# Table building, layer norm and the first projection of a graph network in one block

## Chip, cores and metric

The kernel runs on one core of one Trainium2 chip. The metric is the device time of one execution in microseconds (us), from the first to the last instruction of the program and the little that lies around it; lower is better. The time of a kernel is the median of its runs.

## What is computed

Four layers are applied to node features `x` of 3125 nodes by 256 features, each behind a layer norm and added back to `x`: a graph attention network of two attention layers, a mixture of experts, a second graph attention, and a second mixture of experts. Only the first lines matter here. There are 53125 edges (`src`, `dst`), sorted by `dst`.

```python
def gat_layer(h, W, a_src, a_dst, src, dst, concat):
    hp = (h @ W.T).reshape(n, nh, nf)
    e = (hp[src] * a_src).sum(-1) + (hp[dst] * a_dst).sum(-1)
    e = jnp.where(e > 0, e, 0.2 * e)
    ex = jnp.exp(e - e_max[dst])            # e_max: largest e of each dst
    alpha = ex / (e_sum[dst] + 1e-16)       # e_sum: sum of ex of each dst
    out = segment_sum(hp[src] * alpha[..., None], dst)

x = x + gat(layernorm(x))     # two gat_layers: 4 heads of 64, then 1 head of 256
x = x + ffn0(layernorm(x))
x = x + gnn1(layernorm(x))
x = x + ffn1(layernorm(x))
```

## The kernel before

Nodes are cut into 25 windows of 125 (`W`, `NW`; `NV` is 26, with one window of padding). `xcur` holds `x` as [125 partitions, 26 windows, 256], `z` the normed features in the same shape. The work is a chain of stages, each a block in which every engine has its own program; engines meet at the end of a block, and a stage leaves through `phase` (line 77), which lets GpSimd clear the stage's semaphores in one more small block.

**Tables of tiles** (lines 144 to 346). SyncE loads the two rows of tile ends (`ends`) and the whole of `x` on one semaphore, `s_in` (lines 203, 204). VectorE waits for all three (line 266), works out in which window every tile of edges starts (lines 267 to 282), lets TensorE spread the result over partitions (`p_b`), counts (lines 286 to 297) and signals `s_tb`, at which GpSimd gathers the edge rows `er` (line 231). From `er` VectorE builds gates and codes (lines 303 to 330), signals `s_rows`; TensorE turns them (line 249 and on), VectorE copies the turned tables out (lines 334 to 339) and signals `s_cols`. SyncE stores `gate_tab` and `code_tab` after `s_rows`, and `srcs_tab` (240 KB in runs of 40 bytes) after `s_cols`, and waits for all three stores.

**First projection** (lines 1507 and on, for `l = 0`). A small block clears `amat` on VectorE and loads the attention vectors into it with eight column loads on SyncE. Then `project` (line 392) loads the weights, multiplies the attention vectors into them (`p_a`), and runs the layer norm on VectorE: statistics of 26 windows (`norm_stats`, line 356), moments with a square root on ScalarE (`norm_moments`), then 26 applications (`norm_apply`, line 378). Only then the windows go through: VectorE copies a window of `z` to `win` (line 464), TensorE turns it (line 496), ScalarE copies the turned window out of PSUM (`features`, line 446), TensorE multiplies by 264 columns (`product`, `p_o`), and VectorE copies 260 columns into one of two row buffers `rows` and 4 into `dwin` (lines 1552, 1553). SyncE stores each row buffer with a transfer of its own to `row_tab0` (line 431); a row buffer is filled again when its store has landed. SyncE, VectorE and GpSimd thus keep this order: tables, then norm, then windows.

**Edges of layer 0** (`edges`, line 521) follows. For each of 48 batches GpSimd issues 10 gathers of rows of `row_tab0` (line 611), three batches ahead; TensorE, VectorE and ScalarE work on them. The second attention layer (`l = 1`) uses `project` in the same way as `l = 0`, without a norm.

Of the kernel before, what the change touches and what calls it, by code (L numbers as in the profile page):

```python
# [19 lines left out]
F32 = mybir.dt.float32  # L20
I32 = mybir.dt.int32
ALU = mybir.AluOpType
ACT = mybir.ActivationFunctionType
# [37 lines left out]
def build(nc, t):  # L61
    with ExitStack() as top:
# [35 lines left out]
        row_tab = [nc.dram_tensor(f"row_tab{l}", (NV * W, ATT[l]["ROW"]), F32).ap() for l in range(3)]  # L98
# [44 lines left out]

        with phase() as ph:
            def ps(name, shape):
                return ph.enter_context(nc.psum_tensor(name, shape, F32))
# [34 lines left out]
            p_b = ps("p_b", [PQ, 2, 512])  # L181
            p_t = [ps(f"p_t{k}", [W, 512]) for k in range(3)]
            p_w = ps("p_w", [1, 512])
            p_h = ps("p_h", [8, 512])
# [14 lines left out]
            @block.sync  # L199
            def _(sp):  # L200

                for k in range(2):
                    sp.dma_start(ends_i[0:1, k, :], t["ends"][k:k + 1, :]).then_inc(s_in, 16)
                sp.dma_start(xcur[:, 0:NW, :], t["x"].rearrange("(w p) d -> p w d", p=W)).then_inc(s_in, 16)
                sp.wait_ge(s_rows, 1)
                sp.dma_start(gate_tab.rearrange("(c p) e -> p c e", p=PQ), gate[:]).then_inc(s_out, 16)
                sp.dma_start(code_tab.rearrange("(c p s) e -> p c s e", p=PQ, s=S), dco[:]).then_inc(s_out, 16)
                sp.wait_ge(s_cols, 1)
                sp.dma_start(srcs_tab.rearrange("n p g -> p n g"),
                             srcp[:].rearrange("p (n g) -> p n g", g=G)).then_inc(s_out, 16)  # L210
                sp.wait_ge(s_out, 16 * 3)

# [23 lines left out]
            @block.tensor  # L236
            def _(pe):
                pe.wait_ge(s_const, 6)
                pe.wait_ge(s_stair, 1)
                for k in range(2):  # L240
                    last = mm(p_b[:, k, 0:NT2], ones[0:1, 0:PQ], stair[0:1, k, :], start=True, stop=True)
                last.then_inc(s_bc, 1)
# [10 lines left out]
                last.then_inc(s_tr, 1)  # L253
                pe.wait_ge(s_hf, 1)
# [4 lines left out]

            @block.vector  # L260
            def _(dve):
                v.memset(xcur[:, NW, :], 0.0)
# [38 lines left out]
                vd(v.tensor_scalar(w125[:], wb[:], float(W), None, ALU.mult))  # L301
                dve.wait_ge(s_er, 16 * PC * S)
# [35 lines left out]
                v.tensor_copy(wtab[:], p_w[:, 0:NGRP])  # L338
                v.tensor_copy(hrow[:, 1:NGRP + 1], p_h[:, 0:NGRP])
# [6 lines left out]
                v.tensor_copy(hfirst[:], p_b[:, 0, 0:PC])  # L346


        def norm_stats(dve, src, s_var, s_std):
            with dve.Fori(0, 2) as i:  # L350
                for w in range(NV // 2):
                    window_stats(src, i * (NV // 2) + w)
            norm_moments(dve, s_var, s_std)

        def window_stats(src, w):
            v.bn_stats(stats[:, bass.ds(w, 1), :].rearrange("p a b -> p (a b)"),
                       src[:, bass.ds(w, 1), :].rearrange("p a b -> p (a b)"))

        def norm_moments(dve, s_var, s_std):
            v.drain()  # L360

            v.tensor_tensor(mean[:], stats[:, :, 1], stats[:, :, 4], ALU.add)
            v.tensor_tensor(lt[0][:], stats[:, :, 1], stats[:, :, 4], ALU.subtract)
            vd(v.tensor_tensor(lt[1][:], stats[:, :, 2], stats[:, :, 5], ALU.add))
            v.tensor_scalar(mean[:], mean[:], 0.5, None, ALU.mult)
            vd(v.tensor_scalar(lt[2][:], lt[0][:], 0.25, None, ALU.mult))
            vd(v.tensor_tensor(lt[0][:], lt[0][:], lt[2][:], ALU.mult))
            vd(v.tensor_scalar(lt[1][:], lt[1][:], 1.0 / D, EPS, ALU.mult, ALU.add))
            v.tensor_tensor(lt[0][:], lt[0][:], lt[1][:], ALU.add)
            v.drain().then_inc(s_var, 1)  # L370
            dve.wait_ge(s_std, 1)
            vd(v.reciprocal(rstd[:], lt[2][:]))

        def norm_apply(dve, src, dst):
            with dve.Fori(0, 2) as i:
                for k in range(NV // 2):
                    w = i * (NV // 2) + k
                    v.tensor_scalar(dst[:, bass.ds(w, 1), :].rearrange("p a b -> p (a b)"),
                                    src[:, bass.ds(w, 1), :].rearrange("p a b -> p (a b)"),
                                    mean[:, bass.ds(w, 1)], rstd[:, bass.ds(w, 1)],  # L380
                                    ALU.subtract, ALU.mult)
            v.drain()

        def norm_sqrt(act, s_var, s_std):
            act.wait_ge(s_var, 1)
            a.activation(lt[2][:], lt[0][:], ACT.Sqrt).then_inc(s_std, 1)
# [649 lines left out]
        def split_rows(sp, out_of, in_of, signal):  # L1036

            for lo, hi in ((0, 112), (112, W)):
                sp.dma_start(out_of(lo, hi), in_of(lo, hi)).then_inc(signal, 16)  # L1039

# [467 lines left out]
        with ExitStack() as gat:  # L1508
            for l in range(2):
                H, RW = ATT[l]["H"], D + 2 * ATT[l]["H"]  # L1510
                src = z if l == 0 else None
                with phase() as ph:
                    wnat = sb(f"wnat{l}", [128, KC, D], F32, ph)
                    wts = sb(f"wts{l}", [128, KC, RW], F32, ph)
                    amat = sb(f"amat{l}", [128, KC, 2 * H], F32, ph)
                    rows = [sb(f"grow{l}_{k}", [W, D + H], F32, ph) for k in range(2)]
                    p_a = ph.enter_context(nc.psum_tensor(f"p_a{l}", [128, 512], F32))
                    s_pa, s_am, s_ld2 = sem(f"s_pa{l}"), sem(f"s_am{l}"), sem(f"s_al{l}")

                    def dve_first(dve, s_load, s_wts, _):  # L1520
                        dve.wait_ge(s_pa, 1)
                        v.tensor_copy(wts[:, :, D:RW], p_a[:, 0:KC * 2 * H].rearrange("p (c h) -> p c h", c=KC))
                        v.drain().then_inc(s_wts, 1)

                    def pe_first(pe, _):
                        for ci in range(KC):
                            for co in range(KC):
                                last = mm(p_a[:, ci * 2 * H:(ci + 1) * 2 * H], wnat[:, co, ci * 128:(ci + 1) * 128],
                                          amat[:, co, :], start=co == 0, stop=co == KC - 1)
                        last.then_inc(s_pa, 1)  # L1530

                    with nc.Block() as pre:
                        @pre.vector
                        def _(dve):
                            v.memset(amat[:], 0.0)
                            v.drain().then_inc(s_am, 1)

                        @pre.sync
                        def _(sp):
                            sp.wait_ge(s_am, 1)  # L1540
                            n = 0
                            for k, nm in enumerate(("src", "dst")):
                                for h in range(H):
                                    for o in range(h * (D // H), (h + 1) * (D // H), min(128, D // H)):
                                        m = min(128, D // H)
                                        sp.dma_start(amat[o % 128:o % 128 + m, o // 128, k * H + h:k * H + h + 1],
                                                     t[f"a{l}_{nm}"][o:o + m, :]).then_inc(s_ld2, 16)
                                        n += 1
                            sp.wait_ge(s_ld2, 16 * n)

                    def emit(j, k, p):
                        v.tensor_copy(rows[k][:], p[0:W, 0:D + H])
                        return v.tensor_copy(dwin[:, bass.ds(j, 1), 0:H].rearrange("p a b -> p (a b)"),
                                             p[0:W, D + H:RW])

                    project(f"p{l}_", z, RW,
                            [(wnat[:], t[f"W{l}"].rearrange("(c p) i -> p c i", p=128)),
                             (wts[:, :, 0:D], t[f"WT{l}"].rearrange("(c p) o -> p c o", p=128))], wts, emit,
                            norm=l == 0, dve_first=dve_first, pe_first=pe_first, rows=rows, row_dram=row_tab[l])
# [116 lines left out]
```

## Time and profile before

| | us |
|---|---|
| median of 3 runs | 3640.46 (3640.1 to 3650.29) |
| the profiled execution | 3658.15 |
| its span, first to last instruction | 3656.4 |
| tables, norm and first projection, up to the first load of `edges` | 178.45 |

| engine | busy us | share of the span |
|---|---|---|
| TensorE, matmul | 2623.6 | 72% |
| VectorE | 2145.1 | 59% |
| GpSimd | 1675.8 | 46% |
| ScalarE | 1204.5 | 33% |

The shares are means over stages that have different limits. No engine is busy for the whole span, and each stage has to be read by itself. The stretch that the change touches is the first 178 us.

### The profile page before, as it was taken

What the parts mean: (1) busy time and instruction counts of PE and PEld (TensorE: products, weight loads), DVE (VectorE), ACT (ScalarE), POOL (GpSimd) and SP (SyncE); (2) the same over time, 40 slices, a digit from 0 to 9 for tenths busy, and PEclk for the clock granted to TensorE, in tenths of its full rate; (3) what the DMA queues carried; (4) which work ended last, traced back from release to release, by engine and by line L of the source; (5) the groups of instructions that cost most, each with busy time, mean ns of one, the idle gap of its engine ahead of it and who ended that gap; (6) DMA issues with size and microseconds to landing.
All of it is one profiled execution on the core that took longest, in us unless ns stands there. A gap on an engine that the chain in (4) does not pass through costs nothing. (4 is left out here: it accounts for less than half of the span.)

```text
span 3656.4 us, 57467 instructions
## 1 busy us (share of the span) xinstructions
PE 2623.6 (72%) x12416; PEld 2110.0 (58%) x12417; DVE 2145.1 (59%) x5019; ACT 1204.5 (33%) x2753; POOL 1675.8 (46%) x1709
## 2 busy tenths in 40 slices
PE   0468888874487878853899085888888835499994
PEld 0256666653365666643899043666666624499993
DVE  2467776765477766766322745888888866611113
ACT  0133333321233433321133015565556411033331
POOL 0077777750377777710354006777777500022220
PEclk9966777777777777775799587888888866599997
DMA  2166666630366656504466427777877502255555
GB/s 54 42 160 155 157 161 156 156 99 17 108 155 157 153 154 158 147 23 150 140 211 200 89 70 207 228 227 223 230 226 222 172 3 108 80 168 187 179 181 153
DMA packets 211660, 536.40 MB, mean 147 GB/s; under 512 B 61559, under 2 KB 102108, under 8 KB 203411
## 3 DMA queue, kind: packets, MB, share of 16 engines
q0 software_dynamic: 96192, 284.94, 30.0%
q1 hardware_dynamic: 115027, 250.08, 21.8%
q10 hardware_dynamic: 384, 0.76, 0.1%
q8 instruction: 18, 0.29, 0.0%
q14 instruction: 39, 0.32, 0.0%
HBM read 495.45 MB, written 40.19 MB: 146 GB/s over the span
## 5 line engine op out<-in xcount | busy, mean ns | idle before, releaser
L611 POOL DMA_INDIRECT e_rowbuf<-row_tab,e_idx x1440 | 1432.7, 995 | 957.7 <-DMA e_gates<-gate_tab 490.6
L128 PE MATMUL e_p_z<-e_rowbuf,e_hot 125*126 125x264 f32 (+2 forms) x2880 | 927.4, 478 | 23.0 <-DVE e_rowbuf L877 17.0
L128 PEld LDWEIGHTS e_p_z<-e_rowbuf,e_hot 125*126 125x126 f32 x2880 | 645.2, 234 | 176.9 <-issue 41.2
L128 PE MATMUL e_p_q<-z,e_codet 125*125 x960 | 318.8, 494 | 75.7 <-issue 58.2
L683 ACT ACTIVATE e_zb<-e_p_z 30x264 f32<-30x264 f32 (+1 forms) x480 | 175.0, 379 | 524.1 <-PE e_p_z L128 521.0
L1382 ACT ACTIVATE x_ht<-x_p_h,x_pack 128x128 f32<-128x128 f32 x704 | 201.3, 369 | 438.4 <-PE x_p_h L128 438.4
L128 PEld LDWEIGHTS x_p_h<-x_xt,x_pack 128*128 128x128 f32 x2816 | 337.7, 194 | 6.0
L128 PE MATMUL x_p_h<-x_xt,x_pack 128*128 128x128 f32 x2816 | 338.1, 277 | 0.0
L128 PE MATMUL x_p_y<-x_w,x_ht 128*128 x1408 | 323.4, 379 | 0.0
L128 PEld LDWEIGHTS e_p_q<-z,e_codet 125*125 125x125 f32 x960 | 228.1, 248 | 137.2 <-issue 89.5
L128 PEld LDWEIGHTS e_p_q<-dwin,e_codet 125*125 125x125 f32 x1920 | 261.3, 219 | 77.2 <-issue 73.8
L1303 POOL DMA_INDIRECT y_tab<-x_yb,x_home x120 | 119.5, 996 | 395.0 <-DVE x_yb L1410 391.7
L128 PE MATMUL e_p_q<-dwin,e_codet 125*125 x1920 | 262.9, 270 | 48.2 <-issue 28.6
L806 DVE TENSOR_TENSOR acc<-acc,e_p_z 126x264 f32 (+1 forms) x480 | 198.8, 414 | 150.6 <-ACT e_zb L683 135.1
L798 DVE TENSOR_SCALAR e_hot<-e_p_iota,mcode 125x126 f32<-125x126 f32 x960 | 282.6, 337 | 0.0
L877 DVE TENSOR_TENSOR e_rowbuf<-e_rowbuf,e_p_turn 125x1024 f32<-125x1024 f32 x192 | 275.9, 1478 | 0.8 <-ACT e_p_turn L650 0.8
L128 PEld LDWEIGHTS x_p_y<-x_w,x_ht 128*128 128x128 f32 x1408 | 258.3, 190 | 30.2
L750 PE MATMUL e_p_turn<-ident,e_sc 125*20 125x125 f32 (+2 forms) x288 | 71.8, 343 | 251.0 <-DVE e_sc L850 166.8
L626 ACT ACTIVATE e_codet<-e_codet,iota_neg 125x1250 f32<-125x1250 f32 x144 | 191.9, 1333 | 119.9 <-DMA e_codet<-code_tab 68.6
L750 PEld LDWEIGHTS e_p_turn<-ident,e_sc 125*20 125x20 f32 (+2 forms) x288 | 23.1, 102 | 319.5 <-issue 315.7
L1410 DVE TENSOR_TENSOR x_yb<-x_p_y,x_b 128x256 f32<-128x256 f32 x120 | 50.9, 424 | 256.0 <-PE x_p_y L128 256.0
L628 ACT ACTIVATE e_codet<-e_codet,ones 125x1250 f32<-125x1250 f32 x144 | 192.7, 1338 | 4.7
(281 smaller groups left out, 3066.9 us busy)
## 6 DMA issues: line engine op xcount, KB each, us to landing
e_codet<-code_tab SPq DMA_DIRECT2D x144, 610.4 KB
x_pack<-in_pack SPq DMA_DIRECT2D x56, 1030.0 KB, 5.2
x_pack<-in_pack SPq DMA_DIRECT2D x64, 516.0 KB, 3.6
e_rowbuf<-row_tab,e_idx POOLq DMA_INDIRECT x1440, 5.4
x_got<-y_tab SPq DMA_DIRECT2D x20, 560.0 KB
x_w<-in_w SPq DMA_DIRECT2D x16, 512.0 KB, 9.5
x_w<-in_w SPq DMA_DIRECT2D x8, 1024.0 KB, 12.7
row_tab<-kv SPq DMA_DIRECT2D x26, 250.0 KB
```

What stands on the lines that cost most here:

```text
L128: return nc.tensor.matmul(*args, **kw)
L611: g.indirect_dma_start(out=rowbuf[k][:, q, 0:ATT[l]["ROW"]], out_offset=None, in_=row_tab[l], in_offset=bass.IndirectOffsetOnAxis(ap=idx[k ...
L626: a.activation(codet[k][:], codet[k][:], ACT.Abs, bias=iota_neg[0:W, :]).then_inc(s_far, 1)
L628: a.activation(codet[k][:], codet[k][:], ACT.Relu, scale=-1.0, bias=ones[0:W, 0:1]).then_inc(s_codet, 1)
L683: a.activation(zb[k][96:W + 1, g, :], p_z[g % NZ][96:W + 1, 0:RW], ACT.Copy).then_inc(s_zb, 1)
L750: last = nc.tensor.transpose(p_sc[:, k * W:(k + 1) * W], sc[:, k, :], ident[0:W, 0:W])
L798: v.tensor_scalar(hot[k][:, q, :], p_iota[0:W, 0:W + 1], mcode[:, q % S, bass.ds(n * GG + q // S, 1)], None, ALU.is_equal).then_inc(s_hot, 1)
L806: v.tensor_tensor(into, into, zb[k % KZ][:, g, :] if dots else p_z[g % NZ][:, 0:RW], ALU.add).then_inc(s_acc, 1)
L877: v.tensor_tensor(rows, rows, weight.unsqueeze(3).to_broadcast([W, part.stop - part.start, H, D // H]), ALU.mult).then_inc(s_wv, 1)
L1303: g.indirect_dma_start(out=y_tab[f], in_=yb[k][:], in_offset=None, out_offset=bass.IndirectOffsetOnAxis(ap=home[:, b:b + 1], axis=0)).then ...
L1382: a.activation(ht[k % 2][:, j, :], p_h[k % 2][:, j, :], ACT.Relu if f == 0 else ACT.Gelu, bias=pack[k][:, cf["ob"] + j:cf["ob"] + j + 1]). ...
L1410: v.tensor_tensor(yb[k][:], p_y[k % 2][:, 0:D], b2[:, bass.ds(ex, 1), :].rearrange("p a m -> p (a m)"), ALU.add).then_inc(s_ys, 1)
```

## The change

The first projection moves into the block of the tables; the second keeps `project`. In the new block:

- `x` is loaded in five pieces of five windows, each split into 112 and 13 partitions (`split_rows`), with a semaphore for each piece; VectorE's first wait is for the tile ends alone.
- ScalarE issues the loads of weights and attention vectors. TensorE multiplies them together (`columns`) behind the spreading of the tile ends.
- VectorE computes the 25 windows' statistics and the moments behind `s_tb` and ahead of its wait for `er`, and `shift`, which is minus mean times reciprocal deviation.
- ScalarE applies the norm (`normal`, Identity with `scale` and `bias` from SBUF), copies the turned windows out and copies all 264 product columns into one buffer `rows` of 25 windows (`emit`); VectorE has no part in the loop over windows.
- TensorE runs turn and product for 25 windows, with the turning of the tables behind window 17. There is one PSUM bank for turned windows (`p_tr`) and two for products; `p_w` and `p_h` share a bank.
- SyncE stores the rows in five stores of five windows, each split in two, behind the store of `srcs_tab`. `dwin` is filled by one copy at the end. `row_tab0` has 3125 rows rather than 3250.
- `norm_stats`, `norm_moments`, `norm_sqrt` and `split_rows` move up in the file; two of them take a range.

```diff
+        def gat_rows(l, ph, p_tr, p_o, s_src, evict):
+            rows = sb(name + "rows", [W, NW, RW], F32, ph)
+            def load(act):
+                act.dma_start(wnat[:], ...).then_inc(s_wld, 16)
+                act.dma_start(wts[:, :, 0:D], ...).then_inc(s_wld, 16)
+                act.wait_ge(s_am, 1)
...
+            def turn(pe, j):
+                pe.wait_ge(s_src, j + 1)
+                if j > 0:
+                    pe.wait_ge(s_feat, j)
+                for c in range(KC):
+                    last = nc.tensor.transpose(p_tr[:, c * 128:c * 128 + W], z[:, j, c * 128:(c + 1) * 128],
+                                               ident[0:W, 0:W])
+                last.then_inc(s_turn, 1)
+            def product(pe, j):
...
+                pe.wait_ge(s_feat, j + 1)
+                if j >= 2:
+                    pe.wait_ge(s_emit, j - 1)
+                for c in range(KC):
+                    last = mm(p_o[j % 2][0:W, 0:RW], tr[j % 2][:, c, 0:W], wts[:, c, :], start=c == 0, stop=c == KC - 1)
+                last.then_inc(s_prod, 1)
...
+            def emit(act, j):
+                act.wait_ge(s_prod, j + 1)
+                a.activation(rows[:, j, :], p_o[j % 2][0:W, 0:RW], ACT.Copy).then_inc(s_emit, 1)
+            def store(sp, c):
+                sp.wait_ge(s_emit, 5 * c + 5)
+                split_rows(sp, lambda lo, hi: table[lo:hi, 5 * c:5 * c + 5, :],
+                           lambda lo, hi: rows[lo:hi, 5 * c:5 * c + 5, 0:D + H], s_row)
...
-                sp.dma_start(xcur[:, 0:NW, :], t["x"].rearrange("(w p) d -> p w d", p=W)).then_inc(s_in, 16)
+                for c in range(NW // 5):
+                    split_rows(sp, lambda lo, hi: xcur[lo:hi, 5 * c:5 * c + 5, :],
+                               lambda lo, hi: x_rows[lo:hi, 5 * c:5 * c + 5, :], s_x[c])
...
+                for c in range(NW // 5):
+                    store(sp, c)
                 sp.wait_ge(s_out, 16 * 3)
+                stored(sp)
...
+                columns(pe)
+                turn(pe, 0)
+                for j in range(NW):
+                    if j + 1 < NW:
+                        turn(pe, j + 1)
+                    product(pe, j)
+                    if j == 17:
+                        turn_tables(pe)
...
+            @block.scalar
+            def _(act):
+                load(act)
+                norm_sqrt(act, s_var, s_std, 0, NW)
+                def normal(j):
+                    a.activation(z[:, j, :], xcur[:, j, :], ACT.Identity, scale=rstd[:, j:j + 1],
+                                 bias=shift[:, j:j + 1]).then_inc(s_norm, 1)
+                act.wait_ge(s_shift, 1)
+                normal(0)
+                normal(1)
+                features(act, 0)
+                for j in range(NW):
+                    if j + 2 < NW:
+                        normal(j + 2)
+                    if j + 1 < NW:
+                        features(act, j + 1)
+                    emit(act, j)
...
-                dve.wait_ge(s_in, 48)
+                dve.wait_ge(s_in, 32)
...
                 vd(v.tensor_scalar(w125[:], wb[:], float(W), None, ALU.mult))
+                columns_kept(dve)
+                for c in range(NW // 5):
+                    dve.wait_ge(s_x[c], 32)
+                    for w in range(5 * c, 5 * c + 5):
+                        v.bn_stats(stats[:, w, :], xcur[:, w, :])
+                norm_moments(dve, s_var, s_std, 0, NW)
+                vd(v.tensor_tensor(shift[:], mean[:, 0:NW], rstd[:, 0:NW], ALU.mult))
+                v.tensor_scalar(shift[:], shift[:], -1.0, None, ALU.mult).then_inc(s_shift, 1)
                 dve.wait_ge(s_er, 16 * PC * S)
```

## Rows read from the trace of the kernel before

**Rows 1.** Busy time by stretch (us): engines, granted clock, DMA share, GB/s.
```profile
10.00:20.00 10.00, 0.00 (x0) 0.00 (x0) 0.00 (x0) 0.00 (x0) 0.00 (x0) 1.00 0.34 121
...
69.00:77.00 8.00, 0.35 (x2) 0.27 (x2) 0.48 (x3) 0.00 (x0) 0.00 (x0) 1.00 1.21 30
...
120.00:170.00 50.00, 31.91 (x142) 20.46 (x141) 16.34 (x69) 8.79 (x23) 0.00 (x0) 1.00 0.20 61
```

**Rows 2.** Timeline of the tables: start us, us, engine, line, operation, idle before.
```profile
1.48 0.28 SPq L204 DMA_DIRECT2D xcur<-in_x  x1
...
30.24 0.15 DVE L267 TENSOR_SCALAR iota_neg<-iota_col 128x1 f32<-128x1 f32 x1 [28.31 <-DMA xcur<-in_x]
...
42.38 0.16 DVE L298 TENSOR_TENSOR wb<-wlow,bnum 120x2 f32<-120x2 f32 x1
...
49.56 0.69 DVE L303 CAST er<-er_i 120x1024 f32<-120x1024 int32 x1 [5.79 <-DMA er_i<-in_edges,tb_i]
...
61.54 0.56 PE L249 MATMUL p_t<-ident,mco 120*125 120x120 f32 x1 [25.14 <-DVEq L330]
...
66.13 0.66 DVE L334 COPY mcode<-p_t 125x480 f32<-125x480 f32 x1 [3.97 <-PE p_h L128]
...
68.59 0.42 SPq L209 DMA_DIRECT2D srcs_tab<-srcp  x1
```

**Rows 3.** Timeline of norm and first projection, up to the edges' first load.
```profile
94.54 8.59 DVE L356 BATCH_NORM_STATS2 stats<-xcur  x26 [0.43 <-issue]
...
105.95 8.48 DVE L378 TENSOR_SCALAR z<-xcur,mean,rstd  x26 [0.39 <-issue]
...
116.69 1.97 PE L128 MATMUL p_p_o<-wts,p_tr 128*125 128x264 f32 x4
...
122.30 1.06 PE L128 MATMUL p_p_o<-wts,p_tr 128*125 128x264 f32 x4
...
123.41 1.05 PE L128 MATMUL p_p_o<-wts,p_tr 128*125 128x264 f32 x4
...
178.45 0.30 SPq L593 DMA_DIRECT2D e_codet<-code_tab  x1
```

**Rows 4.** Waits of SyncE's DMA queue, 0 to 200 us: total us, times, longest.
```profile
SPq L80 <- DMA srcs_tab<-srcp: 10.8, 1, 10.8
...
SPq L435 <- DMA row_tab<-grow: 3.2, 1, 3.2
```

**Rows 5.** Waits of all engines, 0 to 200 us.
```profile
DVE grow L1552 <- DMA row_tab<-grow: 33.8, 24, 1.7
```

**Rows 6.** Groups by line, whole span: shapes, count, busy us, mean ns, idle before.
```profile
L626 ACT ACTIVATE e_codet<-e_codet,iota_neg 125x1250 f32<-125x1250 f32 x144 | 191.9, 1333 | 119.9 <-DMA e_codet<-code_tab 68.6 <-ACT e_zb L683 46.3 <-issue 5.0
...
L633 ACT ACTIVATE e_hot<-iota_row,mcode 125x126 f32<-125x126 f32 x480 | 161.7, 390 | 0.0
...
L681 ACT ACTIVATE e_zb<-e_p_z 126x272 f32<-126x272 f32 x240 | 94.8, 395 | 80.6 <-PE e_p_z L128 80.4
...
L446 ACT ACTIVATE p_tr<-p_p_tr 128x250 f32<-128x250 f32 x52 | 19.9, 382 | 131.0 <-PE p_p_o L128 78.3 <-PE p_p_tr L496 52.6
```

**Rows 7.** Stretches of the last stage, columns as in Rows 1: split loads, then split stores.
```profile
3626.00:3628.00 2.00, 0.00 (x0) 0.00 (x0) 1.93 (x5) 0.00 (x0) 0.00 (x0) 0.50 1.14 224
...
3652.00:3654.00 2.00, 0.00 (x0) 0.00 (x0) 0.00 (x0) 0.00 (x0) 0.00 (x0) 0.50 0.94 290
```

**Rows 8.** GpSimd in the edges of layer 0: first and last gather, its waits.
```profile
187.44 0.97 POOL L611 DMA_INDIRECT e_rowbuf<-row_tab,e_idx  x1 [139.76 <-DMA e_gates<-gate_tab]
...
792.04 0.94 POOL L611 DMA_INDIRECT e_rowbuf<-row_tab,e_idx  x1 [0.30 <-issue]
...
POOL e_rowbuf L611 <- issue: 105.2, 345, 0.3
```

**Rows 9.** Two stretches of the edges of layer 0, columns as in Rows 1.
```profile
300.00:400.00 100.00, 84.97 (x331) 64.45 (x331) 71.18 (x181) 36.98 (x68) 75.93 (x80) 0.68 0.62 156
400.00:500.00 100.00, 82.60 (x370) 62.05 (x368) 73.05 (x189) 39.86 (x77) 75.92 (x80) 0.78 0.63 160
```

More of the change, by code:

```diff
@@ L97, in build @@
         srcs_tab = nc.dram_tensor("srcs_tab", (NB, 128, G), I32).ap()
-        row_tab = [nc.dram_tensor(f"row_tab{l}", (NV * W, ATT[l]["ROW"]), F32).ap() for l in range(3)]
+        row_tab = [nc.dram_tensor(f"row_tab{l}", (N if l == 0 else NV * W, ATT[l]["ROW"]), F32).ap() for l in range(3)]
         head_tab = [nc.dram_tensor(f"head_tab{l}", (NGRP, D + 2 * ATT[l]["H"]), F32).ap() for l in range(3)]
@@ L141, in over, with norm_stats, window_stats, norm_moments @@
                 step(n, n % K, n // K)
+        def norm_stats(dve, src, s_var, s_std):
+            with dve.Fori(0, 2) as i:
+                for w in range(NV // 2):
+                    window_stats(src, i * (NV // 2) + w)
+            norm_moments(dve, s_var, s_std)
+        def window_stats(src, w):
+            v.bn_stats(stats[:, bass.ds(w, 1), :].rearrange("p a b -> p (a b)"),
+                       src[:, bass.ds(w, 1), :].rearrange("p a b -> p (a b)"))
+        def norm_moments(dve, s_var, s_std, lo=0, hi=NV, turn=1):
+            at = slice(lo, hi)
+            v.drain()
+            v.tensor_tensor(mean[:, at], stats[:, at, 1], stats[:, at, 4], ALU.add)
+            v.tensor_tensor(lt[0][:, at], stats[:, at, 1], stats[:, at, 4], ALU.subtract)
+            vd(v.tensor_tensor(lt[1][:, at], stats[:, at, 2], stats[:, at, 5], ALU.add))
+            v.tensor_scalar(mean[:, at], mean[:, at], 0.5, None, ALU.mult)
+            vd(v.tensor_scalar(lt[2][:, at], lt[0][:, at], 0.25, None, ALU.mult))
+            vd(v.tensor_tensor(lt[0][:, at], lt[0][:, at], lt[2][:, at], ALU.mult))
+            vd(v.tensor_scalar(lt[1][:, at], lt[1][:, at], 1.0 / D, EPS, ALU.mult, ALU.add))
+            v.tensor_tensor(lt[0][:, at], lt[0][:, at], lt[1][:, at], ALU.add)
+            v.drain().then_inc(s_var, 1)
+            dve.wait_ge(s_std, turn)
+            vd(v.reciprocal(rstd[:, at], lt[2][:, at]))
@@ new lines, in norm_apply @@
+        def norm_apply(dve, src, dst):
+            with dve.Fori(0, 2) as i:
+                for k in range(NV // 2):
+                    w = i * (NV // 2) + k
+                    v.tensor_scalar(dst[:, bass.ds(w, 1), :].rearrange("p a b -> p (a b)"),
+                                    src[:, bass.ds(w, 1), :].rearrange("p a b -> p (a b)"),
+                                    mean[:, bass.ds(w, 1)], rstd[:, bass.ds(w, 1)],
+                                    ALU.subtract, ALU.mult)
+            v.drain()
@@ L180, in build @@
             srcp = sb("srcp", [128, NS], I32, ph)
-            p_b = ps("p_b", [PQ, 2, 512])
+            p_b = ps("p_b", [PQ, 512])[:, 0:2 * NT2].rearrange("p (k e) -> p k e", k=2)
             p_t = [ps(f"p_t{k}", [W, 512]) for k in range(3)]
-            p_w = ps("p_w", [1, 512])
-            p_h = ps("p_h", [8, 512])
+            p_wh = ps("p_wh", [8, 512])
+            p_w, p_h = p_wh[0:1, 0:NGRP], p_wh[:, NGRP:2 * NGRP]
+            p_tr = ps("p_tr0", [128, 512])
+            p_o = [ps(f"p_o0{k}", [128, 512]) for k in range(2)]
+            shift = sb("shift", [W, NW], F32, ph)
+            s_x = [sem(f"a_x{c}") for c in range(NW // 5)]
+            s_var, s_std, s_shift = sem("a_var"), sem("a_std"), sem("a_shift")
+            s_norm = sem("a_norm")
+            clear, load, columns, columns_kept, turn, product, features, emit, keep, store, stored = gat_rows(
+                0, ph, p_tr, p_o, s_norm, ACT.Copy)
             s_in = sem("a_in")
@@ L234, in _, with turn_tables @@
                 pool.wait_ge(s_er, 16 * PC * S)
[L236 to L242, printed above, removed]
+            def turn_tables(pe):
                 pe.wait_ge(s_rows, 1)
@@ L253, in _ @@
                 last.then_inc(s_tr, 1)
+            @block.tensor
+            def _(pe):
+                pe.wait_ge(s_const, 6)
+                pe.wait_ge(s_stair, 1)
+                for k in range(2):
+                    last = mm(p_b[:, k, 0:NT2], ones[0:1, 0:PQ], stair[0:1, k, :], start=True, stop=True)
+                last.then_inc(s_bc, 1)
+                columns(pe)
[6 more added lines that the diff above has]
+                        turn_tables(pe)
                 pe.wait_ge(s_hf, 1)
@@ L258, in _ @@
                 last.then_inc(s_trd, 1)
+            @block.scalar
[15 more added lines that the diff above has]
+                    emit(act, j)
             @block.vector
             def _(dve):
+                clear(dve)
                 v.memset(xcur[:, NW, :], 0.0)
@@ L346, in _ @@
                 v.tensor_copy(hfirst[:], p_b[:, 0, 0:PC])
[L349 to L386, printed above, removed]
+                keep(dve)
         def sem2(name):
@@ L1511, in build @@
                 src = z if l == 0 else None
[L1512 to L1559, printed above, removed]
```

104 lines of the change are left out of this document (99 added, 5 removed).

## The prediction, made before the changed kernel was run

> **What bounds the kernel now.** I read the table of busy shares first. No engine is at its limit over the whole span, so the stage must be read by itself. The change ends where the edges of layer 0 begin, at 178.45 us of the profile [rows 3]; everything before that is a chain. The timeline shows its links. VectorE does nothing for 28.31 us because its first wait covers the load of x, which it doesn't need yet [rows 2]. That load runs at 121 GB/s with a DMA share of 0.34, a third of the engines [rows 1]. Then come 12 us of counting, a gather of 6 us, 12 us of tables, turning and copying, and 10.8 us of waiting for the store of srcs_tab [rows 2, 4]. Only then do weights load and the norm runs, 26 statistics in 8.59 us and 26 applications in 8.48 [rows 3]. The windows follow. There TensorE could do one in 1.11 us (122.30 to 123.41), but VectorE waits 24 times for a row store, 33.8 us in all [rows 3, 5], and SyncE 3.2 us for the last one [rows 4]. So the front is bound by waits that follow one another, each with the other engines idle.
>
> What lies behind it matters for whether a gain survives. In the edges of layer 0 GpSimd issues its 480 gathers from 187.44 to 792.04, one per 1.26 us with nothing but its own 0.3 us of issue between [rows 8]. This stage is bound by GpSimd and starts when the front ends. An earlier end of the front therefore moves the rest as a whole.
>
> **The change, step by step**, as a clock that starts at 0.
>
> *The first wait.* Only the tile ends are waited for. Their landing isn't shown alone. SyncE has issued both by 1.4 us; I take 2 us more, between 0 and the 3.2 us for which the last row store is awaited [rows 4]. VectorE starts at 3.4 us, not 30.24. The added memsets (one of 125x256 and two small ones) lie under this wait; without it they cost about 0.4 us.
>
> *Up to the statistics.* From line 267 to line 298 12.14 us pass (30.24 to 42.38) [rows 2]. That puts the gather's release at 15.5. The four small operations behind it and the copy of the weight columns take 1.7, to 17.2. The copy is a new wait, for ten loads issued by ScalarE and for TensorE's product; behind it the whole of VectorE's program is queued. The loads have from 1 to 15 us to land beside x.
>
> *x in pieces.* 3.2 MB at 224 GB/s, the rate of loads split the same way [rows 7], take 14 us: the last piece lands at about 18, with the 0.5 MB of weights beside it at 20. The statistics need the first piece at 17.2 and the last, 20 windows of 0.33 us on, at 23.8. Covered; if the split brought nothing the last piece would land at 30 and cost 6 to 7 us. The edge rows are gathered meanwhile, asked for at 15.5 and landing 7 us later (42.4 to 49.56 [rows 2]), or some 3 later beside x, and are not needed before 28.7: 6 us of waiting gone.
>
> *Norm.* 25 statistics are 8.26 us, the moments with the square root 2.8 (103.1 to 105.95, the end of the first and the start of the second norm row [rows 3]), shift two small operations, 0.4: the loop may start at 28.7. The 12 us of table work (49.56 to 61.54 [rows 2]) now run beside the loop and end at 40.7. SyncE stores gates and codes then, also beside it.
>
> *The loop.* For each window TensorE needs 1.11 us at full speed [rows 3]. ScalarE has three copies: the turned window 0.38, the product, nearest to a 126x272 copy of 0.395, and the norm [rows 6]. That form, with scale and bias both from SBUF, is not in the trace. From 126 to 1250 elements the form with a bias grows 0.84 ns an element (390 to 1333 ns), so 256 elements with one such operand take 0.50 us; a plain copy is 0.38, and adding the difference again gives 0.62. I take 0.58: ScalarE 1.36 a window. The copies wait on TensorE and one bank holds the turned window, so I take 1.4; bounds are 1.15, TensorE alone, and 2.2, the distance of the first products when TensorE is slow. It is slow at first: the product of 116.69 takes 1.97, twice the 1.06 of 122.30 [rows 3], and that passed within 6 us of its first work. So windows 0 and 1 end at 35.4, and window 17 at 35.4 + 16 x 1.4 = 57.8.
>
> *Tables behind window 17.* Turning them took 4.6 us (61.54 to 66.13 [rows 2]), on a TensorE that had stood idle and, like the product of 116.69, probably ran at half speed; in the middle of the loop I take 2.4. VectorE's copies take 2.5 (66.13 to 68.59), unchanged: srcs_tab is stored from 62.8. The last window leaves ScalarE at about 57.8 + 2.4 + 7 x 1.4 + 0.5 = 70.5.
>
> *Stores.* Everything now queues behind srcs_tab on SyncE. Its packets took about 8 us (69 to 77), at a share above 1, so it fills the engines [rows 1]. The rows are 25 x 125 x 1040 bytes, 3.25 MB; split stores run at 290 GB/s [rows 7], 11 us; at full use of the engines by the load's rate (121/0.34 = 356 GB/s [rows 1]) 9. I take 10 and both in turn: 62.8 + 1 + 8 + 10 = 81.8, with 2.7 for landing, between the 2.5 that srcs_tab took behind its last packet and the 3.2 of the last row store [rows 4]: 84.5. The last piece is in the queue by 72, so the DMA engines end the block and not the loop. The way out took 2.5 us (3.2 us of wait from 172.7, then 178.45 [rows 3, 4]); there is one clearing block and not two, but 29 semaphores to clear: 2.4. The edges start at 86.9 instead of 178.45, **91.5 us earlier**.
>
> *The rest* is unchanged code. 0.5 us of copying dwin lies under the stores. row_tab0 is 130 KB shorter, so tables behind it move in memory; I price that at 0 and keep 4 us either way, because nothing in the trace shows it.
>
> **Sum.** 3656.4 - 91.5 = 3564.9 in the profiled execution's span. That execution took 3658.15, 17.7 us above the median 3640.46. So the median becomes 3640.46 - 91.5 = **3549 us**.
>
> *A rule against it.* VectorE applied the norm in 0.33 us a window [rows 3], ScalarE will need 0.5 to 0.62 [rows 6]. The Trainium skill, "ScalarE: Activation LUTs", rules for kernel authors, says that multiplications, additions and the like belong on VectorE and not on ScalarE. By that rule this trade loses, and it would on engine time alone. The rows say that VectorE is needed for 12 us of tables at the same time, and that the end is set by stores. The page's price for two operands from SBUF (93 ns each, beside 186 ns and 0.833 ns an element) gives 0.585 for the norm and the same sum.
>
> **Rivals.**
> - *The stores overlap.* If the small packets of srcs_tab and the rows share the engines without adding up, the loop sets the end: 70.5, issue and last store 1 + 2.3, landing 2.7, so 76.5; edges at 79, 99 us saved, **3541**. For it: shares above 1 mean that packets wait in queues and don't all move bytes. Against it: one queue, one order.
> - *The front is late.* The ends wait in a queue with x, the split doesn't help, or the weights land behind x: each delays the statistics and all that follows by 6 to 13 us, **3555 to 3562**. For it: three queues now load at once. Against it: the ends are asked for first and are 3.4 KB.
> - *The loop is slow.* If TensorE stays at half speed, or each handshake adds up, a window takes 2.2: window 17 ends 13 us later, and the edges start at 102 with the slower turning, **3564**. For it: one bank for the turned window makes turn and copy alternate. Against it: the granted clock is 1.00 over 120 to 170 with TensorE 64% busy [rows 1], and now it is busier.
> - *Slower than before.* The edges of layer 0 hide TensorE under GpSimd with little to spare: 84.97 us of 100 at clock 0.68 are 58 us at full clock, 82.60 at 0.78 are 64 [rows 9]. Below a mean clock of about 0.6 TensorE no longer fits into GpSimd's time and becomes the bound. At 0.5 throughout, the 605 us of the stage grow by 16 to 28%, 97 to 170 us, and from 92 us on the gain is lost: **3646 to 3718**. For it: 0.68 stands close above 0.6. Against it: nothing in the stage changes, and a TensorE that falls behind is busier, not idler.
> - *It does not shorten the chain at all*, because the stage behind waits for something else than the front's end: within 11 us of before, **3640**. Against it: the gathers' sources are the stores that end the front.
>
> **How the numbers follow.** Forecast 3549 (3544 to 3554): 0.50. Overlapping stores 3541: 0.17. Late front: 0.17. Slow loop: 0.10. Other causes, no gain 0.03, slower 0.03. The predicted time is the likeliest case. The range 3538 to 3563 takes in the forecast, the overlap, the late front and half of the slow loop, with a few us for the memory layout. About 0.3% (11 us) is what a measurement of this kernel can tell from no change: faster 0.94, same 0.03, slower 0.03.
>
> **What would show it.** VectorE's first operation behind its wait starts near 3.4 us; the norm's statistics begin near 17 without a wait for x; a window takes 1.4 us on TensorE with ScalarE over 90% busy; srcs_tab goes out near 63; the edges' first load stands near 87; GpSimd's gathers still follow each other at 1.26 us over 605 us. Wrong if VectorE waits for weights or x, if windows are 2 us apart, or if the last gather of layer 0 comes less than 75 us earlier.

## The result, and the profile after

| us | before | after | forecast |
|---|---|---|---|
| median, runs beside each other | 3645.38 (3640.1 to 3653.45) | 3552.93 (3547.46 to 3559.11) | 3549 |
| ratio, with its 95% interval | | 0.9744 [0.9724, 0.9763] | 0.975 (3549 to 3640.46) |
| profiled execution, its span | 3656.4 | 3545.7 | |
| first load of the edges of layer 0 | 178.45 | 84.27 | 86.9 |

The change makes the kernel 92.5 us faster (3645.38 - 3552.93; four runs each); 91.5 were forecast. The stretch that it touches ends 94.2 us earlier (178.45 - 84.27). The profiled spans lie further apart, 110.7 us; the other 16.5 come from stages that the change leaves alone, and the last section says what is known of them.

First, the timeline of the changed kernel: start, duration, engine, line, operation, and in brackets the idle time before and what ended it.

```profile
2.90 1.08 SPq L187 DMA_DIRECT2D xcur<-in_x  x2
...
3.57 0.15 DVE L447 TENSOR_SCALAR iota_neg<-iota_col 128x1 f32<-128x1 f32 x1 [1.29 <-DMA ends_i<-in_ends]
...
15.69 0.16 DVE L478 TENSOR_TENSOR wb<-wlow,bnum 120x2 f32<-120x2 f32 x1
...
17.16 0.17 DVE L230 COPY r_wts<-p_o 128x16 f32<-128x16 f32 x1
17.26 8.25 DVE L486 BATCH_NORM_STATS2 stats<-xcur 125x6 f32<-125x256 f32 x25
...
28.19 0.69 DVE L491 CAST er<-er_i 120x1024 f32<-120x1024 int32 x1
28.32 1.09 ACT L425 ACTIVATE z<-xcur,shift,rstd 125x256 f32<-125x256 f32 x2 [0.90 <-DVE shift L489]
...
30.65 1.97 PE L128 MATMUL p_o<-r_wts,r_tr 128*125 128x264 f32 x4
...
32.80 1.06 PE L128 MATMUL p_o<-r_wts,r_tr 128*125 128x264 f32 x4
...
40.14 0.34 SPq L351 DMA_DIRECT2D gate_tab<-gate  x1
...
54.97 0.39 ACT L261 ACTIVATE r_rows<-p_o 125x264 f32<-125x264 f32 x1
...
57.27 0.66 DVE L522 COPY mcode<-p_t 125x480 f32<-125x480 f32 x1 [16.48 <-PE p_wh L128]
...
58.52 0.39 ACT L261 ACTIVATE r_rows<-p_o 125x264 f32<-125x264 f32 x1 [0.51 <-PE p_o L128]
...
59.73 0.42 SPq L354 DMA_DIRECT2D srcs_tab<-srcp  x1
60.19 6.78 SPq L187 DMA_DIRECT2D row_tab<-r_rows  x1
...
65.78 0.39 ACT L261 ACTIVATE r_rows<-p_o 125x264 f32<-125x264 f32 x1 [0.50 <-PE p_o L128]
...
84.27 0.31 SPq L743 DMA_DIRECT2D e_codet<-code_tab  x1
```

Read against [rows 2, 3]: VectorE starts at 3.57 and not at 30.24, while x is still being asked for. The 25 statistics from 17.26 on have no bracket and no gap, so nothing is awaited: x is there, piece after piece. The cast of `er` at 28.19 has none either, where 5.79 us stood before. ScalarE's norm follows at 28.32; the tables run beside the loop, and VectorE then idles 16.48 us until TensorE has turned them. The last copy is at 65.78, but the edges begin only at 84.27. The stretches in between, and the waits of SyncE's queue up to 100 us (total, times, longest), tell why. Columns of the first fence as in [rows 1].

```profile
35.00:40.00 5.00, 4.81 (x25) 3.26 (x24) 4.25 (x11) 4.34 (x13) 0.00 (x0) 1.00 0.00 0
...
64.00:68.00 4.00, 1.95 (x10) 1.31 (x8) 0.42 (x2) 1.23 (x4) 0.00 (x0) 1.00 1.53 35
68.00:72.00 4.00, 0.00 (x0) 0.00 (x0) 0.00 (x0) 0.00 (x0) 0.00 (x0) 0.79 1.14 163
72.00:78.00 6.00, 0.00 (x0) 0.00 (x0) 0.00 (x0) 0.00 (x0) 0.00 (x0) 0.50 1.08 335
78.00:82.00 4.00, 0.00 (x0) 0.00 (x0) 0.00 (x0) 0.00 (x0) 0.00 (x0) 0.50 0.43 132
```

```profile
SPq L351 <- DVEq L518: 29.8, 1, 29.8
SPq L354 <- DVEq L528: 18.7, 1, 18.7
...
SPq L187 <- ACT r_rows L261: 6.0, 1, 6.0
SPq L273 <- DMA row_tab<-r_rows: 5.7, 1, 5.7
```

From 68 us on no compute engine works at all. The DMA engines are full, first with the small packets of srcs_tab (35 GB/s at a share of 1.53, from 64 us on), then with rows at 335 GB/s. In the loop TensorE, VectorE and ScalarE work side by side, yet its end isn't the end of the block: SyncE waits 18.7 us for the data of srcs_tab, every row store stands behind it in SyncE's program, and all of it then drains. The first row store shows how the small packets hold up the rest: issuing it takes SyncE 6.78 us (60.19 to 66.97), where the store of srcs_tab just before took 0.42. The 6.0 us that the view of waits puts on the copies for the row stores fall into this issue; the first store needs only the first five windows, and they were copied by 38 us.

Of the 94.2 us, 77.3 are won before the statistics start (17.26 instead of 94.54): 26.7 by the first wait, 50.6 because the statistics no longer stand behind the rest of the tables, the way out of their block and the loading of weights. The other 16.9 lie between there and the edges (67.0 us instead of 83.9). No run takes the 50.6 apart further.

GpSimd in the edges of layer 0, first and last gather, beside [rows 8]:

```profile
93.90 0.97 POOL L761 DMA_INDIRECT e_rowbuf<-row_tab,e_idx  x1 [72.90 <-DMA e_gates<-gate_tab]
...
698.81 0.95 POOL L761 DMA_INDIRECT e_rowbuf<-row_tab,e_idx  x1 [0.30 <-issue]
```

The stage takes 604.9 us (698.81 - 93.90) where it took 604.6 (792.04 - 187.44). The front's gain passes through it whole.

### The profile page after: what moved, and what is told of

The parts are those of the page before. It is cut to its first block and busy times, and to the rows that moved or that the text cites. A ratio compares the mean times of both kernels' runs of the same rounds, so it can differ in the third digit from the quotient of the medians.

```text
span 3545.7 us, 56944 instructions
## 1 busy us (share of the span) xinstructions
PE 2605.8 (73%) x12410; PEld 2104.7 (59%) x12411; DVE 2119.7 (60%) x4919; ACT 1223.0 (34%) x2802; POOL 1676.7 (47%) x1709
## 5 line engine op out<-in xcount | busy, mean ns | idle before, releaser
L128 PE MATMUL e_p_z<-e_rowbuf,e_hot 125*126 125x264 f32 (+2 forms) x2880 | 917.7, 475 | 24.1 <-DVE e_rowbuf L1027 17.8
L128 PEld LDWEIGHTS e_p_q<-dwin,e_codet 125*125 125x125 f32 x1920 | 264.9, 222 | 78.1 <-issue 75.5
```

## The experiments

The theory: the block ends a fixed drain after srcs_tab enters SyncE's queue, since its packets and all rows queue behind one another; what comes before counts only as far as it delays that moment. The rivals: the loop over windows, or SyncE's issuing of the stores, sets the end; or the parts of the change are worth something by themselves. Where nothing else is said, an edit is made to the changed kernel, and the measure is the edges' first load, 84.27 there.

**Three row stores ahead of srcs_tab.** The theory says that rows stored early needn't drain late.

```diff
+                for c in range(3):
+                    store(sp, c)
                 sp.wait_ge(s_cols, 1)
...
-                for c in range(NW // 5):
+                for c in range(3, NW // 5):
                     store(sp, c)
```

> SyncE issues the row stores of the first three pieces ahead of its wait for the turned tables, so they go out beside the loop and not behind the store of srcs_tab. Theory (the DMA queue behind srcs_tab ends the block: srcs_tab goes out at 59.7 and its packets and 3.25 MB of rows drain one after the other until 80): only two pieces, 1.3 MB, are left behind srcs_tab, last packet near 73, first load of the edges near 77 instead of 84.3. Rival (the loop over windows, its last copy at 66.2, or SyncE's issuing ends the block): first load of the edges stays at 84 within 1 us.

Measured: 79.24, 5.0 us earlier, though srcs_tab went out at 60.49 and the last copy was at 66.53, both 0.75 later; 3549.93 us. (Two executions of the changed kernel itself lie 1.8 us apart at this point, 84.27 and 86.03.) The loop's end moved the other way, so it doesn't set the block's. The first row store, now ahead of srcs_tab, is issued in 0.46 us and not in 6.78; the first one behind srcs_tab takes 7.26. The size is short of 7; two fifths of the rows still go out behind srcs_tab, and SyncE still waits 5.3 us for the last landing.

**Tables turned behind window 8.** The same drain, started earlier.

```diff
-                    if j == 17:
+                    if j == 8:
                         turn_tables(pe)
```

> TensorE turns the tables behind window 8 and not 17; nothing else. Theory (what counts is when srcs_tab enters the queue, since everything drains behind it): turning ends near 46, srcs_tab goes out near 48 and not 59.7, its packets are through by 57, the rows follow the loop. Now the loop ends the block: last copy at 66, last piece stored by 70, landed by 72, edges' first load near 75 instead of 84.3. Rival (srcs_tab and rows share the engines, and the block's end is the sum of bytes behind the loop): 81 or later.

Measured: srcs_tab out at 47.72, the last copy at 65.80, edges from 73.36, 10.9 us earlier; 3542.05 us. The loop ended where it did before (65.78) and the block didn't. The queue went out 12.0 us earlier and the block gained 10.9; the loop has now become the bound, with 3.2 us of waiting for the last row store, as in [rows 4]. SyncE's issuing doesn't set the end either: behind srcs_tab the first row store takes 7.17 us to issue here too, but the last two take 0.30 and 0.48, right behind the last copy.

**x in one transfer.** The pieces taken away, the rest as changed.

```diff
-                    split_rows(sp, lambda lo, hi: xcur[lo:hi, 5 * c:5 * c + 5, :],
-                               lambda lo, hi: x_rows[lo:hi, 5 * c:5 * c + 5, :], s_x[c])
+                sp.dma_start(xcur[:, 0:NW, :], x_rows).then_inc(s_x[0], 16)
...
-                    dve.wait_ge(s_x[c], 32)
+                    dve.wait_ge(s_x[0], 16)
```

> x comes in one transfer over 125 partitions again, on its own semaphore; VectorE's first wait stays with the tile ends, the statistics wait for the whole. Theory (the pieces matter because the split uses all DMA engines, 13 to 17 us and not 28): x lands at 31, the statistics start there and not at 17.3, everything behind them comes 13 to 14 us later, edges' first load near 98. Rival (the gain of the front is the earlier first wait alone, the pieces are worth nothing): 84 within 2 us.

Measured: 102.52, 18.3 us later; 3580.85 us. VectorE's first statistics, and the stretch from 10 to 30 us:

```profile
34.52 0.75 DVE L484 BATCH_NORM_STATS2 stats<-xcur 125x6 f32<-125x256 f32 x2 [17.21 <-DMA xcur<-in_x]
```

```profile
10.00:30.00 20.00, 1.88 (x8) 1.78 (x8) 5.64 (x22) 0.00 (x0) 4.16 (x4) 1.00 0.39 135
```

In one piece the loads move at a share of 0.39, weights and edge rows included, near the 0.34 of [rows 1]; x lands at 34.5, later than the 30.24 of before, since weights and edge rows now load beside it. Its last packet ends at 29.9 in the kernel before, with nothing beside it, at 32.1 beside the edge rows alone (the run with only the wait moved, below), and at 34.1 here. All 17.2 us of that wait show in the end.

**First wait for all of x.** The pieces kept, the short wait undone.

```diff
                 dve.wait_ge(s_in, 32)
+                for c in range(NW // 5):
+                    dve.wait_ge(s_x[c], 32)
```

> x comes in five split pieces, but VectorE's first wait is for the tile ends and all of x again. Theory (the chain of counting starts with the first wait): x has landed at about 18.5, counting starts there and not at 3.6, nothing behind it waits for DMA any more, edges' first load 15 us later, near 99. Rival (the counting has slack because the statistics could only start with x anyway): 5 us or less.

Measured: counting starts at 17.84 instead of 3.57 (14.3 later), the edges at 99.88 (15.6 later); 3560.33 us. With the split, all of x is there by 17.8; the forecast said 18 for x alone and 20 with the weights beside it, as they are here. In this run and in the one before, srcs_tab goes out at 74.88 and 77.72, and the edges follow 25.0 and 24.8 us later; in the changed kernel it is 24.5, in its second execution 25.2. So the way from srcs_tab to the edges keeps its length when the whole front comes later (the loop comes later with it, so this alone doesn't part the two).

**VectorE applies the norm.** As before the change, but in the new block.

```diff
-                    if j + 2 < NW:
-                        normal(j + 2)
...
+                for w in range(NW):
+                    v.tensor_scalar(z[:, w, :], xcur[:, w, :], mean[:, w:w + 1], rstd[:, w:w + 1],
+                                    ALU.subtract, ALU.mult).then_inc(s_norm, 1)
```

> VectorE applies the norm to all 25 windows (subtract and multiply, as before the change), ahead of its wait for the edge rows; ScalarE only copies the turned windows and the products. Theory (ScalarE's three copies, 1.35 us of 1.31 to 1.4 a window, set the loop): a window takes 1.1 to 1.15 on TensorE, the tables end 8.3 us later, near 48.5, still ahead of window 17 near 52; srcs_tab goes out 3 us earlier, near 56.5, and the edges' first load comes near 81. The rule that such work belongs on VectorE then holds, by 3 us. Rival (the prediction's reading that VectorE has no time for it): the tables end behind window 17, srcs_tab goes out at 60 or later, edges at 84 or later.

Its timeline, and the groups of ScalarE's instructions up to 90 us of the changed kernel (line, engine, operation, shapes, count | busy us, mean ns | idle before):

```profile
27.96 8.16 DVE L480 TENSOR_SCALAR z<-xcur,mean,rstd 125x256 f32<-125x256 f32 x25
...
56.92 0.42 SPq L354 DMA_DIRECT2D srcs_tab<-srcp  x1
...
82.98 0.31 SPq L735 DMA_DIRECT2D e_codet<-code_tab  x1
```

```profile
L425 ACT ACTIVATE z<-xcur,shift,rstd 125x256 f32<-125x256 f32 x25 | 14.7, 590 | 0.9 <-DVE shift L489 0.9
L261 ACT ACTIVATE r_rows<-p_o 125x264 f32<-125x264 f32 x25 | 9.8, 391 | 6.5 <-PE p_o L128 6.0
L256 ACT ACTIVATE r_tr<-p_tr 128x250 f32<-128x250 f32 x25 | 9.3, 372 | 2.4 <-PE p_tr L238 2.4
```

25 applications cost VectorE 8.16 us ahead of its tables, and ScalarE's 14.7 us of norm go. Windows now follow at 1.11 us, TensorE's own pace [rows 3], instead of 1.3; srcs_tab leaves 2.8 us earlier and the edges begin 1.3 earlier, at 82.98, or 3.1 earlier against the change's second profile (86.03), which was taken beside it. The way from srcs_tab to the edges was 26.1 us here; why it is longer isn't shown. The one time, 3550.64 us, can't show a gain of that size, and the 1.3 us are less than the 1.8 by which two executions of the changed kernel differ at this point. The forecast's sentence that VectorE is needed for the tables at that time is wrong: delayed by 8 us, the tables are still done before TensorE comes to turn them at 51.95. The Trainium skill, "ScalarE: Activation LUTs", rules for kernel authors, gives multiplications and additions to VectorE. The trace agrees on engine time (8.16 us on VectorE, 14.7 on ScalarE) and on the pace of the loop; the 1.3 to 3.1 us at the end of the block point the same way without being clear of the spread.

**Row stores in one piece.** The split into 112 and 13 partitions undone.

```diff
-                split_rows(sp, lambda lo, hi: table[lo:hi, 5 * c:5 * c + 5, :],
-                           lambda lo, hi: rows[lo:hi, 5 * c:5 * c + 5, 0:D + H], s_row)
+                sp.dma_start(table[:, 5 * c:5 * c + 5, :],
+                             rows[:, 5 * c:5 * c + 5, 0:D + H]).then_inc(s_row, 16)
```

> The five row stores are not split into 112 and 13 partitions; each is one transfer over 125. Theory (the split lets all DMA engines carry the drain, which ends the block): 3.25 MB at the 121 GB/s of a load over 125 partitions take 27 us and not 10; the first three pieces still stand behind srcs_tab; edges' first load near 101 instead of 84.3. Rival (the drain is set by srcs_tab and by HBM, not by the number of engines): within 3 us of 84.

Measured: 106.22, 21.9 us later; 3579.99 us. The last stretch of its block:

```profile
72.00:100.00 28.00, 0.00 (x0) 0.00 (x0) 0.00 (x0) 0.00 (x0) 0.00 (x0) 0.50 0.34 105
```

The loop and srcs_tab are as they were (SyncE's waits for them are the same 29.8 and 18.7 us); the drain alone grew, at 105 GB/s and a share of 0.34 instead of 335 and 1.08. That is 5 us more than expected, mostly since 3.25 MB take 31 us at 105 GB/s and 27 at the 121 of the forecast. This is the theory's sharpest test: only the drain was changed. SyncE issues five stores here and not ten, so the number of issues can't be the cause. The Trainium skill, "DMA: Bandwidth & Descriptors", "Why a DMA increments its semaphore by 16 and not by 1", has a rule for it: a transfer uses the largest number of engines up to 16 that divides the outermost count of both its sides. An estimate by that rule is 5 engines for 125 partitions, a share of 0.31, and all 16 for 112; the trace agrees with 0.34 and 1.08.

**Only the wait, in the kernel before.** Edits to the old kernel from here: x on a semaphore of its own that SyncE awaits at the block's end.

```diff
-                sp.dma_start(xcur[:, 0:NW, :], t["x"].rearrange("(w p) d -> p w d", p=W)).then_inc(s_in, 16)
+                sp.dma_start(xcur[:, 0:NW, :], t["x"].rearrange("(w p) d -> p w d", p=W)).then_inc(s_x, 16)
...
-                dve.wait_ge(s_in, 48)
+                dve.wait_ge(s_in, 32)
```

> The kernel before with one part of the change alone: VectorE's first wait is for the tile ends, x keeps its single transfer, on a semaphore of its own that SyncE awaits at the end of the block. Theory (the counting needs no x, and x in one transfer lands by 31 us while the norm comes at 94): counting starts at 3.4 and not at 30.2, and everything behind it moves by 26.5 us: edges' first load near 152 instead of 178.45. The pieces of x are worth nothing here. Rival (tables and the gather of edge rows are slowed by the load beside them, or the block waits for something else): 160 or later.

Measured: edges from 154.72 instead of 178.45, 23.7 us earlier; 3624.47 against 3650.25 beside it, 25.8. Counting starts 27.7 us earlier (2.50); 2.6 of that are lost in the wait for the edge rows, which load beside x (8.38 for 5.79), and 1.2 in the wait for srcs_tab (12.0 for 10.8), which the next run shows too (12.2), with x in pieces. In this order x in one slow transfer costs some 2.6 us: its last packet ends at 32.1, and the norm starts at 70.78.

**Only the pieces, in the kernel before.** All on the first wait.

```diff
+                for c in range(NW // 5):
+                    for lo, hi in ((0, 112), (112, W)):
+                        sp.dma_start(xcur[lo:hi, 5 * c:5 * c + 5, :],
+                                     x_rows[lo:hi, 5 * c:5 * c + 5, :]).then_inc(s_in, 16)
...
-                dve.wait_ge(s_in, 48)
+                dve.wait_ge(s_in, 192)
```

> The kernel before with the other part alone: x in five pieces of 112 and 13 partitions, all of them on the first wait. Theory: x lands at 16 to 18 and not at 30, the counting starts 12 to 14 us earlier, edges' first load near 165 instead of 178.45. With the wait alone worth 26.5 and this 13, the two are not additive in the kernel before, where the wait alone hides the whole load. Rival (the split load is no faster): 178 within 2 us.

Measured: counting starts at 17.47, the statistics at 83.27 (11.3 us earlier), as expected; the edges at 156.86, 21.6 earlier and not 13; 3627.19 us. The rest is the store loop, which the edit leaves alone. The 26 row stores of layer 0 by the timelines (start, duration from the first issue to the last) of before, of the wait alone and of the pieces alone:

```profile
119.44 53.29 SPq L431 DMA_DIRECT2D row_tab<-grow  x26
```

```profile
95.70 53.29 SPq L433 DMA_DIRECT2D row_tab<-grow  x26
```

```profile
108.18 43.79 SPq L435 DMA_DIRECT2D row_tab<-grow  x26
```

9.5 us of the 21.6 are this loop; without them 12.1 are left. The two parts aren't additive: by the run before, the old order with the wait moved leaves the pieces some 2.6 us to gain (the two together weren't run in the old kernel), and only with the norm ahead of the tables are they worth 18 us.

**A version of both findings.** The tables are turned behind window 8, one row store goes ahead of srcs_tab, and VectorE, idle once its tables are built, applies the norm for windows 9 to 24.

```diff
-                    if j == 17:
+                    if j == 8:
...
+                store(sp, 0)
                 sp.wait_ge(s_cols, 1)
...
-                    if j + 2 < NW:
+                    if j + 2 < 9:
...
+                for w in range(9, NW):
+                    v.tensor_scalar(z[:, w, :], xcur[:, w, :], mean[:, w:w + 1], rstd[:, w:w + 1],
+                                    ALU.subtract, ALU.mult).then_inc(s_late, 1)
```

> Tables turned behind window 8, first row store ahead of srcs_tab, and VectorE norms windows 9 to 24 when its tables are done, ScalarE the first nine. By the theory the loop now ends the block, at 1.1 us a window from window 9 on: last copy near 63, edges' first load near 70 instead of 84.3, 14 us less than the change; 3539 where the change takes 3553. Rival (the DMA drain is still last): edges at 73 or later, as with the early tables alone.

The change itself was run again beside it:

> The change as it is, timed beside the combined version on the same chip: 3553, ratio 0.974 to the kernel before, edges' first load at 84.

| five runs each | median us | ratio to before |
|---|---|---|
| before (nine runs) | 3654.29 (3644.19 to 3659.22) | 1 |
| the change | 3558.83 (3556.64 to 3563.68) | 0.9746 [0.9729, 0.9762] |
| this version | 3537.4 (3533.99 to 3546.33) | 0.9688 [0.9669, 0.9707] |

It beats both, by 21.4 us over the change in the medians, and the ranges don't touch. Its edges begin at 72.18, 13.9 earlier than the 86.03 of the change's execution beside it, though 2 later than expected; so some 7 of the 21.4 lie outside the front. The loop told of in the last section differs by as much in the two profiles (44.40 us here, 51.27 there); whether it did in the other runs isn't shown. Two stretches near the block's end:

```profile
60.00:65.00 5.00, 3.98 (x22) 2.98 (x20) 0.42 (x2) 2.37 (x7) 0.00 (x0) 1.00 1.07 289
65.00:70.00 5.00, 0.00 (x0) 0.00 (x0) 0.00 (x0) 0.00 (x0) 0.00 (x0) 0.60 0.59 180
```

The DMA engines now work under the loop, and only 5 us remain behind the last copy (63.81) before the last landing (69.1, the end of SyncE's wait). By this reading the loop itself, at TensorE's 1.11 us a window, would be next; that wasn't tried.

## Why the prediction was right

The forecast case was the one that came: stores that drain one after another behind srcs_tab. Step by step:

- *The first wait* ended at 3.57 (3.4 forecast).
- *Up to the statistics*: line 478 at 15.69 (15.5), the weight columns at 17.16 (17.2), statistics at 17.26, without a wait for x or for weights. The bound of 15 us on the weights wasn't needed.
- *x in pieces* was covered, and the wait for edge rows is gone. But the price without the split, given as 6 to 7 us, was 18.3 in the run. Some 4 of the difference are the landing, 34.5 and not 30; the other 7 come from the run's own form, in which the first of the statistics waits for all of x, while the step priced slow pieces, for which only the last ones wait.
- *Norm*: the loop started at 28.32 (28.7). ScalarE's form took 590 ns; 0.58 was worked out from rows. The Trainium skill, "ScalarE: Activation LUTs", "What ACT_TABLE_LOAD costs", gives a price by which the estimate was 0.585; the 590 ns agree.
- *The loop* was mis-sized by a little. A window took 1.3 us (54.97 to 33.89 for the copies of windows 17 and 1, 21.08 over 16 = 1.32; 1.4 forecast), with TensorE busy 96% and ScalarE 87% of 35 to 40 us (over 90% forecast). Only the first product was slow, 1.97 and then 1.06, and the second window was done at 33.9, not 35.4. The granted clock reads 1.00 from 30 to 35 us all the same, so the trace doesn't say why the first was slow. Together window 17 ended 2.8 us early.
- *Tables*: turning cost 2.3 us (58.52 - 54.97 is 3.55, less a window of 1.3), 2.4 forecast; VectorE's copies 2.5. srcs_tab went out at 59.73 (62.8).
- *Stores*: from there to the last landing 21.5 us (59.73 to 81.2, the end of SyncE's 5.7), 21.7 forecast. This is the term that carried the forecast, and that it fits to 0.2 is partly luck. SyncE had the last store out at 75.5 (72 forecast), and the last packets ended near 80.6, 20.9 us behind the issue of srcs_tab (19 forecast); the landing then took 0.6 us and not 2.7. Two errors of about 2 us cancel.
- *The way out* took 3.1 us (81.2 to 84.27) and not 2.4.

Sum: 3.1 us early at srcs_tab, 0.2 less drain, 0.7 more way out: 86.9 became 84.27.

The mechanism held. That the medians agree with the forecast to 1 us (92.5 and 91.5) is luck in part. The runs of the two kernels spread over 13 and 12 us, and the 178.45 that the forecast started from holds a store loop of 53.29 us, which took 43.79 in another execution of the same code (the pieces alone); from such an execution the forecast would have come out some 9 us smaller, by this estimate.

Of the rivals, overlapping stores (edges at 79) falls by the drain, and by what the two edits of row stores did to it; the late front and the slow loop didn't come. Edges that turn into TensorE's stage didn't either: its stretch of 100 us, taken at about the same place of the stage as the first of [rows 9], is as before:

```profile
206.80:306.80 100.00, 84.08 (x354) 64.30 (x353) 72.68 (x185) 38.45 (x73) 75.79 (x80) 0.74 0.62 158
```

What was wrong is a judgement beside the sum, that VectorE has no time for the norm. It stood on the tables' 12 us alone and didn't ask by when they are needed: VectorE then waits 16.48 us for TensorE.

## What to carry to other kernels

When stages are merged so that stores gather at the end of a block, put the block's end at the moment the last kind of data enters the queue plus the drain of everything behind it, and place the small-packet store early: here 12 us earlier in the queue were 10.9 at the end, while the compute loop had slack. How long SyncE takes to issue the next store (here 6.78 us behind srcs_tab, 0.46 ahead of it) shows in the timeline whether something holds the queue up. Before an engine is called too busy, look up who waits for its work and how long that engine then idles. The worth of a part (the pieces of x) depends on the order around it, so a part measured alone in the old kernel (some 12 us without the store loop) says little of it in the new one (18.3).

## What was not expected of the hardware

The loop of 26 row stores through two buffers, unchanged code, has two durations. For the second attention layer, from the timelines of before and of after:

```profile
898.64 51.49 SPq L431 DMA_DIRECT2D row_tab<-grow  x26
```

```profile
801.50 44.62 SPq L581 DMA_DIRECT2D row_tab<-grow  x26
```

In the twelve profiled executions it took either 44.4 to 45.4 us or 51.2 to 51.9, and the changed kernel shows both (44.62, and 51.27 in its second profile); layer 0's old loop shows 53.29 and 43.79. VectorE waits 23 times in it for a store to land, 29.7 us in all in the first of these and 24.3 in the second. Why a landing takes longer in one execution than in another stays open: no run here separates it. It accounts for 6.9 of the 16.5 us by which the profiled spans differ beyond the front. Of the other 9.6, 7.9 are in the three stages of edges, which end 1.9, 2.2 and 3.8 us sooner after their start in the changed kernel's profile; the first two differ by 2.2 and 1.8 between the changed kernel's own two profiles, the third by 3.0 between the kernel before and its edit with the pieces alone, so this isn't shown to come from the change. The forecast carried the store loop as nothing; it is one reason why one execution of each kernel, 110.7 us apart, says less than the medians.
